# Splitting the last expert's weights in the opening of the early tiles instead of in the row stage

## The edit

Expert 7 is left out of ScalarE's and GpSimd's work of step f = 3. ScalarE splits it after the row stage's last instruction, ahead of the copy of the last batch's `s2` row; GpSimd subtracts its three low parts after its waits for the rows' store and the first list, ahead of `clamp_root` and the first four gathers. The loads of the weights and TensorE's waits are as before.

```diff
+        def is_last(f):
+            return isinstance(f, int) and f == B - 1
...
@@ ScalarE, step_rows @@
                     from_ring(b, ("s2", 0), s2_row, F1)
-                    if f is not None:
+                    if not is_last(f):
                         expert_parts(f * 2 + 1, range(2))
...
-                    if not first(f):
+                    if not first(f) and not is_last(f):
                         expert_parts(f * 2 + 1, range(2, 3))
...
@@ ScalarE, before the tiles @@
+            expert_parts(E - 1)
             from_ring(L, ("s2", 0), s2_row, F1)
             silu_high(0, 0)
             tiles(act, tile)
...
@@ GpSimd, step_rows @@
                     low_parts(f * 2, range(2, 3))
-                    if not first(f):
+                    if not first(f) and not is_last(f):
                         low_parts(f * 2 + 1, range(1))
...
-                if f is not None:
+                if f is not None and not is_last(f):
                     low_parts(f * 2 + 1, range(0 if first(f) else 1, 3))
...
@@ GpSimd, before the tiles, behind wait_ge(r_lists, 1) @@
+            low_parts(E - 1)
             clamp_root(L)
             gather(0, 0)
             gather(1, 1)
```

## The computation

```python
x = x + tanh(g_xattn[0]) * vmap(_expert_forward)(_layernorm(x), fside, ctx)   # int8-like products, SiLU gate
x = x + tanh(g_ffn[0]) * _L0_ffn_ref(_layernorm(x), w_router, w1, w3, w2)

def _L0_ffn_ref(x, w_router, w1, w3, w2):          # E = 8 experts, T*B = 2048 tokens, C = 512, F = 256
    logits = xt @ w_router
    top_vals, top_idx = top_k(logits, 2)
    w = zeros((N, E)).at[arange(N)[:, None], top_idx].add(softmax(top_vals))
    g, u = einsum('nc,ecf->enf', xt, w1), einsum('nc,ecf->enf', xt, w3)
    outs = einsum('enf,efc->enc', silu(g) * u, w2)
    return einsum('enc,ne->nc', outs, w)
```

## Baseline

| what | value |
|---|---|
| time, median of 3 runs (lowest to highest) | 428.14 us (422.29 to 428.81) |
| the profiled execution: its own time, its span | 426.94 us, 425.1 us |
| granted TensorE clock, mean | 0.883 of full speed |
| busy: PE, DVE, ACT, POOL | 76%, 64%, 50%, 60% |
| chain that ended last, largest shares | DMA out<-arena 20%, issue 18%, POOL 9% |
| gathers of the tiles, issue to landing | 39, median 4.4 us |
| granted clock in slices 18 to 22 of 40 (181 to 234 us), tenths | 7 5 8 9 9 |

### One profiled run, no edit

How to read it: one execution, slowest core, us unless ns; L and a number is a source line. 1 busy time by engine, 2 the same in 40 slices (tenths; PEclk the granted TensorE clock), 3 DMA queues, 4 the chain that set the end, 5 groups by cost and what they waited for, 6 DMA issues and landing times.

```text
span 425.1 us, 7464 instructions
## 1 busy us (share of the span) xinstructions
PE 324.4 (76%) x2056; PEld 203.1 (48%) x2057; DVE 270.0 (64%) x811; ACT 211.8 (50%) x356; POOL 254.8 (60%) x226
## 2 busy tenths in 40 slices
PE   0528646775689746774899989799989999999960
PEld 0516534464546534453655556355445555555520
DVE  3594999979988899958464733776744444444420
ACT  2777579976798868940062263322223333333320
POOL 1492579878697878871725954474534555565430
PEclk9956968979589777975899998999989999999996
DMA  7837453577147643222424656376555556676551
GB/s 245 277 97 238 170 189 99 196 251 237 63 152 228 235 130 99 99 101 103 127 41 72 165 109 110 60 182 124 102 96 101 108 100 107 122 127 123 99 75 25
DMA packets 33256, 57.21 MB, mean 135 GB/s; under 512 B 2956, under 2 KB 13452, under 8 KB 33228
## 3 DMA queue, kind: packets, MB, share of 16 engines
q0 software_dynamic: 8736, 20.77, 27.2%
q1 hardware_dynamic: 24492, 36.09, 25.6%
HBM read 38.11 MB, written 18.75 MB: 134 GB/s over the span
## 4 chain that ended last, share of the span: by engine, by line
DMA 20%; issue 18%; POOL 9%; DVE 6%; PE 5%; ACT 3%; POOLq 2%; DVEq 0%; ACTq 0%
DMA out<-arena 20%; POOL arena L1361 4%; POOL out L1382 3%; POOLq L1378 2%; PE bank L1418 2%; DVE bank L462 1%; ACT arena L1084 1%; PE bank L1667 1%; ACT arena L1078 1%; POOL arena L1327 1%; PE bank L1425 1%; PE bank L1408 1%; DVE arena L603 1%; POOL arena L1247 1%; DVE arena L510 1%
## 5 line engine op out<-in xcount | busy, mean ns | idle before, releaser
L1382 POOL DMA_INDIRECT out<-arena x39 | 61.7, 1582 | 85.2 <-ACT arena L1207 41.5
L1418 PE MATMUL bank<-consts,arena 128*128 128x128 f32 x384 | 68.6, 333 | 34.9 <-ACT arena L1084 14.1
L1418 PEld LDWEIGHTS bank<-consts,arena 128*128 128x128 f32 x384 | 54.5, 170 | 47.8 <-issue 27.1
L1532 PE MATMUL bank<-w,arena 128*128 x156 | 60.8, 390 | 2.8 <-DVE arena L959 1.6
L1533 PE MATMUL bank<-w,arena 128*128 x156 | 60.9, 390 | 0.0
L1169 ACT ACTIVATE arena<-bank 128x256 f32<-128x256 f32 x39 | 14.9, 382 | 78.1 <-PE bank L1538 78.1
L959 DVE COPY arena<-bank 128x512 int32<-128x512 int32 x39 | 26.9, 690 | 34.3 <-PE bank L1526 33.2
L1361 POOL DMA_INDIRECT arena<-rows,arena x39 | 39.8, 1021 | 11.2 <-issue 11.2
L973 DVE COPY arena<-bank 128x256 int32<-128x256 int32 x39 | 16.5, 423 | 42.3 <-PE bank L1561 42.2
L1171 ACT ACTIVATE arena<-arena 128x256 f16<-128x256 f32 x39 | 16.2, 416 | 51.2 <-DVE arena L966 51.2
L1538 PE MATMUL bank<-w,arena 128*128 x156 | 40.0, 379 | 0.0
(11 more groups left out here) (187 smaller groups left out, 673.7 us busy)
## 6 DMA issues: line engine op xcount, KB each, us to landing
arena<-in_L_ffn_w SPq DMA_DIRECT2D x24, 512.0 KB, 4.0
arena<-in_x SPq DMA_DIRECT2D x7, 1024.0 KB, 5.5
rows<-arena SPq DMA_DIRECT2D x4, 1056.0 KB, 4.7
arena<-in_fside_BxS2xS SPq DMA_DIRECT2D x4, 1024.0 KB, 6.3
out<-arena SPq DMA_DIRECT2D x4, 1024.0 KB, 6.6
arena<-in_ctx SPq DMA_DIRECT2D x4, 512.0 KB, 3.6
arena<-in_x SPq DMA_DIRECT2D x4, 256.0 KB, 3.4
arena<-rows,arena POOLq DMA_INDIRECT x39, 4.4
```

Of the source, the lines that this page charges most:

```text
L1382: pool.indirect_dma_start(out_rows, bass.IndirectOffsetOnAxis(list_s[:, g:g + 1], 0), yo[s], None, compute_op=ALU.add).then_inc(scattered[ ...
L1418: ins = nc.tensor.transpose(ps[:, i * P:(i + 1) * P], src[:, i, c * P:(c + 1) * P], ident)
L1532: nc.tensor.matmul(ps, lhs(0, c), rhs(c, 0), start=c == 0, stop=False)
```

## On the chip

The kernel now needs 1.5% more time.

| | before | after |
|---|---|---|
| time, median of 4 runs (lowest to highest) | 426.62 us (422.29 to 428.81) | 432.08 us (431.61 to 432.45) |
| ratio, after to before | | 1.015, 95% interval 1.0095 to 1.0206 |
| span of the profiled execution | 425.1 us | 430.6 us |

The change makes the kernel about 1.5% slower by the ratio; the medians lie 5.5 us, or 1.3%, apart. Each ratio and its interval leave out the executions in a slower state of the chip, while each median takes in all, so the quotient of two medians can differ from the ratio by a few tenths of a per cent.

A forecast was written before the change was run, and what follows sets the result against it. The prediction took the chain of waits to run from the tiles' opening, set by GpSimd's first gathers, through the scatters to the end: 428.1 + 6.4 - 0.9 + 0.5 = 434.1; it predicted 434.0 us, 8 in 10 between 429.5 and 439.0.

The forecast's parts named there:

- Step 1: Third full step: without ScalarE's last two passes ahead of the normalization, the step can end about 0.9 us sooner.
- Step 2: Opening of the expert tiles: three GpSimd subtractions delay every first gather by 6.4 us, nearly all showing; less 0.9, 5.5 us later.
- Step 3: First tile: TensorE idles longer after its warming transposes; a clock fall adds up to 2.6 us to twelve products, counted as 0.5.
- The way to no loss that the forecast thought the strongest: Early tiles wait for scatters and the last batch's row work with enough slack; only the 0.9 us gain is left, 427.2 us.

## Looking back

### Why the kernel became slower, and where the forecast was right

The forecast was 434.0 us from 428.1 us (its terms add up to 434.1 us, a loss of 6.0 us). The kernel took 432.08 us; the loss measured was 5.5 us in the first session (426.62 to 432.08 us) and 5.7 us in a later one (423.38 to 429.06 us). The direction and the mechanism held, but two terms of the sum were mis-sized, one too large and one too small at the opening, so it is partly luck that the totals lie so close.

**Main cause.** The change puts GpSimd's three subtractions for the last expert behind its wait for the first list and ahead of the first four gathers. They took 6.24 us there (199.11 to 205.35 us), right after 9.13 us in which GpSimd had idled. TensorE can't begin a tile without gather 0, so its opening waits, and the kernel takes 5.5 us longer. With nothing but that call moved ahead of the wait the kernel took 1.0021 times the time of before (interval 0.9974 to 1.0069), against 1.0147 to 1.015 with the call behind it: the loss is gone, and the same work is done. TensorE also waits for the last of the low parts, but that one was done at 205.40 us, 4.5 us before tile 0 was turned, and held up nothing.

**Step 1: the row stage ends 0.9 us sooner. It held.** ScalarE's last two passes stood between the normalization's input and its start. With them gone the normalization starts with its input, and the wait for the list ended 0.5 to 1.1 us sooner, counted from a common point ahead of the change. With ScalarE's passes put back and GpSimd's subtractions still out of the step, it ended where it had before (54.14 us against 54.16 us). So the six passes and three subtractions that left the step, over 12 us of work on two engines, were worth about 1.1 us at most: nearly all of it had run while the engines waited anyway. The passes cost nothing in their new place either, as forecast: ScalarE did them from 185.24 to 191.02 us and then waited 16.02 us for TensorE.

**Step 2: nearly all of the 6.4 us shows in the opening. Too large.** The forecast took the gather's median of 4.4 us from issue to landing and concluded that TensorE had used gather 0 as it landed. It had not: before, the chain that ended last ran through TensorE's 48 warming transposes (5.30 us) and four small ones, and tile 0 was turned (its own transposes began) 4.45 us after gather 0's issue (201.69 to 206.14 us). In the changed kernel, where nothing but the landing held it, tile 0 was turned 3.66 us after (206.26 to 209.92 us). If the gather was as quick before, 0.8 us of slack lay there. Counted from the common point gather 0 starts 5.15 us later and tile 0 is turned 4.4 us later, where the forecast had 5.5 us.

**Step 3: 0.5 us, at most 2.6 us, for a fall of TensorE's clock. The fall came and cost up to 2.2 us at the opening, more than the forecast counted; no loss of it was seen at the end.** After the warming transposes TensorE idled for 2.77 us, did four small transposes and idled for 2.60 us, and the granted clock fell from 1.00 to about 0.5. In the Trainium skill, "TensorE: Matmul & The Clock Gate", section "What's actually happening", the two levels are 1.2 and 2.4 GHz; the trace agrees, with products that started 0.43 us apart and later 0.22 us apart. The twelve products of the first tile took 5.0 us (212.69 to 217.67 us) in place of 2.8 us (208.50 to 211.27 us), and the first scatter came 6.8 us later than before in one trace of the changed kernel and 6.0 us in the other. With 112 warming transposes in place of 48 the clock stayed at 1.00 through the first tile and the first scatter followed gather 0 sooner, by 1.1 us beside the changed kernel on the same chip; but the ratio was 1.0140 (interval 1.0109 to 1.0171) beside 1.0147 without.

Where that lead went can be narrowed down. On that chip it was still 1.4 us at the scatter of tile 7 and gone at that of tile 8. About the scatter of tile 7 TensorE does the last batch's narrow router products. In five of the seven traces (the kernel before, the first trace of the changed kernel, both traces with longer warming, the one with the subtractions moved ahead) the clock fell again at these products or right behind them, to a mean of 0.66 to 0.83 over the 10 us from their start, and the two scatters lay 9.0 to 10.4 us apart. In the other two (the second trace of the changed kernel, and the one with ScalarE's passes put back) it stayed at 1.00, and they lay 7.0 us apart. Whether this second fall is what takes the lead in, and what decides whether it comes, stays open; in the earlier pair of traces, without and with longer warming, the clock fell there in both, and the lead at tile 8 was 4.5 us. From run to run the stretch from the first to the last scatter varies by 3 us.

**The way to no loss that the forecast thought the strongest, early tiles with enough slack to take in a late opening, did not hold for the gathers' delay**: gather 0 comes 4.6 to 5.5 us later, by the span's start or by the common point, and the time is 5.5 to 5.7 us longer, so nothing of it was seen to be taken in.

### What to carry to other kernels

Work moved into an idle stretch must stand ahead of the wait that makes the engine idle. Behind the wait it was added to the path here, although the engine had idled for 9.13 us ahead of 6.24 us of work. Take the idle time's releaser from the timeline first, then place the call. And ask of work that leaves a stage what of it stood between an input and the instruction that needed it; here that was one engine's two passes, worth about 1.1 us at most out of more than 12 us of work.

### What the runs showed of the hardware

Three small VectorE operations of the opening took about 2 us each while GpSimd subtracted. VectorE's timeline after the change:

```profile
199.41 1.86 DVE L880 SCALAR_TENSOR_TENSOR arena<-arena,consts 128x17 f32<-128x17 f32 x1
201.30 2.05 DVE L850 SCALAR_TENSOR_TENSOR arena<-arena,consts 128x17 f32<-128x17 f32 x1
203.39 2.04 DVE L852 TENSOR_SCALAR arena<-arena 128x17 int32<-128x17 f32 x1
```

The same three before the change, when GpSimd did the small power and issued a gather at that time:

```profile
201.08 0.17 DVE L876 SCALAR_TENSOR_TENSOR arena<-arena,consts 128x17 f32<-128x17 f32 x1
201.29 0.18 DVE L846 SCALAR_TENSOR_TENSOR arena<-arena,consts 128x17 f32<-128x17 f32 x1
201.50 0.17 DVE L848 TENSOR_SCALAR arena<-arena 128x17 int32<-128x17 f32 x1
```

Each of them ended at about the end of one subtraction (201.3, 203.3 and 205.4 us), as if it had waited for that one to be over, and all three work between SBUF tiles alone. The Trainium skill, "SBUF — State Buffer", section "SBUF: two separate sides", says that VectorE and GpSimd share a pair of ports as an exclusive lock, which an operation of VectorE needs in a two-port mode, or with two SBUF inputs while GpSimd's operation reads SBUF; the trace agrees, with 1.86 to 2.05 us in place of 0.17 to 0.18 us. For the third, with one input, that takes a two-port mode, which no run here shows. The wait cost nothing here: VectorE's next work on the path was the copy of tile 0, ahead of which it idled for 4.46 us more. With the subtractions moved ahead of the wait the same three took 0.17 to 0.18 us again, and VectorE's operations beside the subtractions there were not slowed: four of 128x128 with an input in PSUM took 1.11 us together, as in the kernel before.
